# Reordered ends of both attentions, with the layernorm's normalisation on ScalarE, in a two-layer gated cross-attention kernel

## Chip, cores and metric

One core of a Trainium2 chip. The metric is the device time of one execution in microseconds, as the median of several runs.

## What is computed

Two layers, each a gated cross-attention and a gated feed-forward network (FFN), on `x` of 4 batches x 256 rows x 512 columns and a context of 4 x 64 x 512, all in float32:

```
x = x + tanh(g_xattn[0]) * L0_xattn(layernorm(x), ctx)   # 32 heads of 128, 4 key/value heads, keys: ctx and x
x = x + tanh(g_ffn[0])   * L0_ffn(layernorm(x))          # (silu(x Wg' ag) * (x Wu' au)) Wd' ad, inner 1376
x = x + tanh(g_xattn[1]) * L1_xattn(layernorm(x), ctx)   # 32 heads, 8 key/value heads, keys: ctx; rmsnorm of q and k, mask
x = x + tanh(g_ffn[1])   * L1_ffn(layernorm(x))          # (silu(x Wg') * (x Wu')) Wd', inner 1792
layernorm(x) = (x - mean(x)) / sqrt(var(x) + 1e-5)       # along a row
```

## The kernel before

`x` lies in SBUF as 8 tiles of 128 rows (`x_sb`); a batch is two tiles. For precision each float32 operand of a product is split into a rounded part (`_hi`) and the rest (`_lo`). ScalarE copies an accumulator or a weight chunk to `_hi`, VectorE (or GpSimd, for weights) subtracts it to get `_lo`, and TensorE makes three products in place of one (two where a weight is float16). Each engine has its own instruction list, written by hand as Python functions with the prefixes `pe_` (TensorE, PE), `ac_` (ScalarE, ACT), `ve_` (VectorE, DVE), `po_` (GpSimd, POOL); SyncE issues weight chunks into a ring of 4 stages in a fixed order, each after the stage's last reader. Semaphores alone order the engines, and an engine runs its own list strictly in order. PSUM has eight banks of 128 x 512, named `bank_s` (0, 1), `bank_o`, `bank_t` (0 to 2), `bank_a`, `bank_b`.

Layernorm of a batch `b` before stage `k`: `ve_ln_stats` (L392: two row statistics, their aggregates, the variance `ln_var`), `po_ln` (L403: power -0.5 on GpSimd, `ln_rstd`), `ve_ln_norm` (L408: subtract the mean, multiply by `ln_rstd`, two tiles, on VectorE), `pe_ln` (eight transposes into two banks), `ac_ln` (copy to `xT_hi`), `ve_ln_lo` (`xT_lo`). k = 1 precedes FFN 0, k = 3 FFN 1.

Attention 0 goes over 4 key/value heads; for each, 16 units of one batch and two query heads. A unit i has `pe_q`, four `pe_scores`, `ve_max`, `ac_exp`, `po_dup` (GpSimd copies a part of the probabilities), three `pe_pT` transposes with `ac_pT`/`ve_pT`, `pe_pv`, `ac_o`/`ve_o` (to `oT_hi`, `oT_lo`), and `pe_wo` in two halves, each two banks, which `ve_add0` adds to `x_sb`. `ve_gain` makes the factor of the add. The last head's units 12 to 15 are the hand-written `pe_tail0`, `ac_tail0`, `ve_tail0`, `po_tail0` (L624, L807, L923, L1019). `pe_tail0_ffn` runs `pe_wo` of unit 15 after the first gate/up step of FFN 0.

Attention 1 goes over 8 heads of keys with 4 query heads each, a unit is one batch, and a pass of the loop has 8 units. A unit has `pe_q1` in two parts, `pe_s1` in two parts (scores and squares of q), `ve_s1`, then on GpSimd the rms power `po_rms`, two logit operations, after `ve_log_max` the subtraction, `ac_exp1`, `ve_rec1`, `po_norm1` (to `prob1n`), then `pe_p1T` (transposes), `ac_p1T`/`ve_p1T`, and `pe_o1` in two halves onto one bank, each added by `ve_add1`. `pe_vw` multiplies v by the output weights, four times per pair of units, into one bank, with `ac_vw`/`ve_vw`. The last pass is written out with the same unit functions (`pe_unit1` and its fellows with `last`), and the layernorm of batches 0 and 1 hangs on its units 6 and 7.

An FFN goes twice (512 rows each) over its 128-wide slices. A step has `pe_gu` (gate and up, 4 chunks of 128 rows, 512 columns), `ac_silu`, `ve_h`, `pe_down` (onto four banks over the whole half). `pe_ffn` begins once `xT_lo` of batches 0 and 1 is there; step 0 of `pe_down` follows the second `pe_gu`, as soon as the attention's last adds are done (`x_done`). Two lines set it:

```
            pe.wait_ge(l_lo, NT * k + NT // 2)
            pe_gu(pe, n, 0, 0)
```

## Time and profile before

| | before |
|---|---|
| median of 3 runs | 1586.78 us (1585.9 to 1587.21) |
| profiled execution, its own time | 1584.82 us |
| its span | 1583.0 us |
| mean granted TensorE clock | 0.992 |
| PE busy | 1530.9 us (97%) |
| DVE busy | 1052.2 us (66%) |
| ACT busy | 802.1 us (51%) |
| POOL busy | 514.6 us (33%) |

A time of a row is microseconds from the start of the span. A granted clock of 1.00 is 2.4 GHz and 0.50 is 1.2 GHz. "[4.10 <-DVE oT_lo L897]" says that the engine had been idle for 4.10 us until VectorE's `oT_lo` released it. PEld is TensorE's loading of weights, which runs beside its products.

### The profile page before, as it was taken

The numbers are of one execution on the slowest core, as the hardware profiler recorded it, in microseconds if no ns is written. First come the engines' busy times: TensorE is split into PE (matmuls) and PEld (weight loads), VectorE is DVE, ScalarE is ACT, GpSimd is POOL, SyncE is SP. The second block draws the span as 40 slices with busy tenths as digits, with TensorE's granted clock in tenths as the row PEclk, the third lists the DMA queues.
The fourth block names the chain that finished last, engine by engine and source line by source line (L and its number), as shares of the span: only waits on it lengthen the run. The fifth ranks groups of instructions, "written<-read, shape, count | busy, mean of one in ns | idle before, by whom it ended". The sixth has DMA issues, their size and how long they took to land.

```text
span 1583.0 us, 24806 instructions
## 1 busy us (share of the span) xinstructions
PE 1530.9 (97%) x8472; PEld 1310.2 (83%) x8472; DVE 1052.2 (66%) x2286; ACT 802.1 (51%) x1602; POOL 514.6 (33%) x373
## 2 busy tenths in 40 slices
PE   6999999999999999999899999999999999979998
PEld 5788887888788888888688787899999999957887
DVE  5677667776677676877741525888888888864232
ACT  4455455554455545555343334656666666535443
POOL 3111111111112111111244445667766776530000
PEclk9999999999999999999999999999999999989999
DMA  6000100000000000000022334011111211002222
GB/s 195 1 28 28 41 28 16 28 32 23 30 27 28 14 15 27 28 21 14 27 89 91 97 99 137 28 55 54 53 40 40 66 40 28 11 14 70 70 70 87
DMA packets 102492, 74.60 MB, mean 47 GB/s; under 512 B 33904, under 2 KB 89200, under 8 KB 102384
## 3 DMA queue, kind: packets, MB, share of 16 engines
q1 hardware_dynamic: 102384, 73.23, 15.6%
q8 instruction: 59, 0.97, 0.2%
q14 instruction: 49, 0.40, 0.1%
HBM read 71.12 MB, written 2.10 MB: 46 GB/s over the span
## 4 chain that ended last, share of the span: by engine, by line
PE 66%; issue 22%; DVE 6%; POOL 5%; ACT 1%; DMA 0%; SPq 0%; POOLq 0%; DVEq 0%; ACTq 0%
PE bank_a L453 14%; PE bank_s L453 11%; PE bank_t L1374 6%; PE bank_b L453 5%; PE bank_t L1087 5%; PE bank_s L1332 3%; PE bank_s L495 3%; PE bank_b L563 3%; PE bank_t L1363 2%; PE bank_t L563 2%; PE bank_t L536 2%; PE bank_t L453 2%; PE bank_b L1087 2%; POOL wq_lo L986 1%; POOL wo_lo L986 1%
## 5 line engine op out<-in xcount | busy, mean ns | idle before, releaser
L1005 POOL TENSOR_TENSOR prob<-prob,ones 128x256 f32<-128x256 f32 x64 | 39.2, 613 | 618.0 <-ACT prob L726 618.0
L726 ACT ACTIVATE prob<-bank_s,nmax 128x320 f32<-128x320 f32 x256 | 132.7, 523 | 131.1 <-DVE nmax L854 131.1
L453 PE MATMUL bank_a<-xT_hi,wq_hi 128*128 128x512 f32 (+1 forms) x512 | 179.6, 351 | 1.1 <-DVE qT_lo L864 1.1
L453 PE MATMUL bank_a<-xT_lo,wq_hi 128*128 128x512 f32 (+1 forms) x512 | 173.6, 339 | 0.0
L453 PE MATMUL bank_a<-xT_hi,wq_lo 128*128 128x512 f32 (+1 forms) x512 | 173.2, 338 | 0.0
L772 ACT ACTIVATE pT_hi<-bank_t 128x512 fp32r<-128x512 f32 x188 | 106.0, 597 | 106.1 <-PE bank_t L536 101.2
L854 DVE TENSOR_REDUCE nmax<-bank_s 128x1 f32<-128x320 f32 x256 | 115.7, 486 | 32.2 <-PE bank_s L495 32.2
L453 PE MATMUL bank_s<-xT_lo,gu_hi 128*128 128x512 f32 x300 | 118.7, 396 | 0.0
L453 PE MATMUL bank_s<-xT_hi,gu_hi 128*128 128x512 f32 x300 | 118.7, 396 | 0.0
L882 DVE SCALAR_TENSOR_TENSOR x_sb<-bank_b,gain,x_sb 128x512 f32<-128x512 f32 x128 | 95.2, 743 | 24.5 <-PE bank_b L563 24.4
L536 PEld LDWEIGHTS bank_t<-ident,prob 128*128 128x128 f32 x752 | 89.8, 141 | 24.8 <-issue 6.8
L536 PE MATMUL bank_t<-ident,prob 128*128 128x128 f32 x752 | 104.8, 275 | 5.6 <-issue 4.8
L453 PEld LDWEIGHTS bank_a<-xT_hi,wq_lo 128*128 128x128 f32 x512 | 96.9, 189 | 12.0
L453 PEld LDWEIGHTS bank_a<-xT_lo,wq_hi 128*128 128x128 f32 x512 | 96.5, 188 | 9.9
L453 PEld LDWEIGHTS bank_a<-xT_hi,wq_hi 128*128 128x128 f32 x512 | 96.6, 189 | 9.1 <-DVE qT_lo L864 1.6
L889 DVE TENSOR_TENSOR pT_lo<-bank_t,pT_hi 128x512 fp32r<-128x512 f32 x124 | 85.8, 692 | 24.0 <-ACT pT_hi L772 22.1
L882 DVE SCALAR_TENSOR_TENSOR x_sb<-bank_t,gain,x_sb 128x512 f32<-128x512 f32 x128 | 95.1, 743 | 0.5 <-PE bank_t L563 0.5
L897 DVE TENSOR_TENSOR oT_lo<-bank_s,oT_hi 128x512 fp32r<-128x512 f32 x62 | 42.9, 692 | 73.3 <-ACT oT_hi L776 73.3
L1672 DVE TENSOR_TENSOR vw_lo<-bank_t,vw_hi 64x512 fp32r<-64x512 f32 x128 | 87.6, 684 | 2.0
L1144 ACT ACTIVATE h_hi<-h 128x512 fp32r<-128x512 f32 x50 | 31.6, 632 | 112.4 <-DVE h L1183 60.3
L986 POOL TENSOR_TENSOR gu_lo<-stage,gu_hi 128x1024 fp32r<-128x1024 f32 x22 | 52.7, 2396 | 106.4 <-ACT gu_hi L1121 106.4
L1483 ACT ACTIVATE vw_hi<-bank_t 64x512 fp32r<-64x512 f32 x128 | 75.7, 591 | 12.2 <-PE bank_t L1363 9.8
(279 smaller groups left out, 4618.8 us busy)
## 6 DMA issues: line engine op xcount, KB each, us to landing
stage<-in_wq SPq DMA_DIRECT2D x16, 512.0 KB, 3.7
stage<-in_wo SPq DMA_DIRECT2D x16, 512.0 KB, 3.7
stage<-in_wq1T SPq DMA_DIRECT2D x16, 512.0 KB, 3.6
stage<-in_wo1T SPq DMA_DIRECT2D x16, 512.0 KB, 3.7
stage<-in_wg0T SPq DMA_DIRECT2D x22, 256.0 KB, 3.0
stage<-in_wu0T SPq DMA_DIRECT2D x22, 256.0 KB, 3.4
stage<-in_wd0T SPq DMA_DIRECT2D x22, 256.0 KB, 3.4
stage<-in_wg1T SPq DMA_DIRECT2D x28, 128.0 KB, 2.3
```

Source lines behind the costliest of these rows:

```text
L453: mm = pe.matmul(out_ap, a(c), b(c), start=first and c == chunks[0] and n == 0, stop=last and c == chunks[-1] and n == len(passes) - 1)
L536: mm = pe.transpose(pT_bank_of(i, step, last)[:, j * P:(j + 1) * P], pT_chunk(i, j, c), ident[:, :])
L563: mm = pe.matmul(wo_bank[c][:, :], o[:, q0:q0 + P], w[:, par, hh, :], start=n == 0, stop=n == 2)
L726: ac.activation(prob[:, i % 2, j, 0:KVL0], bank_s[j % 2][:, 0:KVL0], ACT.Exp, bias=nmax[:, j:j + 1], accum_out=rsum[:, i % 2, j:j + 1]).th ...
L772: ac.activation(pT_hi[:, PT_ORDER[step], :], pT_bank_of(i, step, last)[:, :], ACT.Copy).then_inc(a_thi, 1)
L854: ve.tensor_reduce(nmax[:, j:j + 1], bank_s[j % 2][:, 0:KVL0], AX_X, ALU.max, negate=True).then_inc(a_max, 1)
L882: ve.scalar_tensor_tensor(out=x_sb[:, t, :], in0=wo_bank[c][:, :], scalar=gain[:, i % 2, j:j + 1], in1=x_sb[:, t, :], op0=ALU.mult, op1=AL ...
L889: ve.tensor_tensor(pT_lo[:, c, :], bank[:, :], f32(pT_hi[:, c, :]), ALU.subtract).then_inc(a_tlo, 1)
L986: po.tensor_tensor(dst, src, f32(hi), ALU.subtract).then_inc(done, 1)
L1087: mm = pe.matmul(ffn_acc[q][:, :], t[h][:, par, q * P:(q + 1) * P], t[w][:, par, :], start=f == 0 and k == 0, stop=f == nf - 1 and k == le ...
L1374: mm = pe.matmul(o1_bank[:, :], p[:, hp, c * P:(c + 1) * P], w[:, i // 2 % 2, i % 2, hp, :], start=hp == 0 and k == 0, stop=hp == 1 and k ...
L1672: ve.tensor_tensor(vw_lo[rows, a, b, c, :], w1_bank[rows, :], f32(vw_hi[rows, a, b, c, :]), ALU.subtract).then_inc(b_wlo, 1)
```

## The change

Four things change, and the loops between the tails stay as they are.

1. For k = 1 and 3, batches 0 and 1, ScalarE normalises (`ac_ln_norm`): Identity with scale `ln_rstd` and bias `ln_bias` = -mean x rstd, which GpSimd makes with two small multiplications around its power (`po_ln_bias`).
2. The first two gate/up steps of each FFN are each cut into two halves of 256 columns, one per batch (`pe_gu_half`); a half does its `xT_hi` products before it waits for `xT_lo`. The halves stand among the last `pe_wo` or `pe_o1`. FFN 1 gets other banks (`ffn_g`, `ffn_u`, `ffn_acc`), and the layernorm's transposes too.
3. The tail of attention 0 is reordered on all four engines.
4. The last four units of attention 1 get lists of their own (`pe_tail1`, `ac_tail1`, `ve_tail1`, `po_tail1`), with a second buffer for `p1T` in odd units, and the last two `pe_o1` with their adds stand after the halves (`pe_tail1_last`, `ve_tail1_last`).

The diff, cut to its core:

```diff
-ffn_g, ffn_u = [bank_s[0], bank_s[1]], [bank_o, bank_a]
-ffn_acc = [bank_t[0], bank_t[1], bank_t[2], bank_b]
+ffn_g = [(bank_s[0], bank_s[1]), (bank_a, bank_s[0])]
+ffn_u = [(bank_o, bank_a), (bank_b, bank_s[1])]
+ffn_acc = [(*bank_t, bank_b), (*bank_t, bank_o)]
...
+def po_ln_bias(po, k, b, nmean_done):
+    po.wait_ge(l_var, BATCH * k + b + 1)
+    po.tensor_tensor(ln_bias[:, 2 * b:2 * b + 2], ln_mv[:, 2 * b:2 * b + 2, 0], neg_one[:, 0:2],
+                     ALU.mult).then_inc(l_nmean, 1)
+    po_ln(po, k, b)
+    po.wait_ge(l_nmean, nmean_done)
+    po.wait_ge(l_rstd, BATCH * k + b + 1)
+    po.tensor_tensor(ln_bias[:, 2 * b:2 * b + 2], ln_bias[:, 2 * b:2 * b + 2], ln_rstd[:, 2 * b:2 * b + 2],
+                     ALU.mult).then_inc(l_bias, 1)
+def ac_ln_norm(ac, k, b, bias_done):
+    ac.wait_ge(l_bias, bias_done)
+    if b > 0:
+        ac.wait_ge(l_xn, NT * k + 2 * b)
+    for t in (2 * b, 2 * b + 1):
+        ac.activation(ln_out[:, t % 4, :], x_sb[:, t, :], ACT.Identity, bias=ln_bias[:, t:t + 1],
+                      scale=ln_rstd[:, t:t + 1]).then_inc(l_xn, 1)
...
-    pe_pT(pe, g, 15, 0, True)
+    for step in range(3):
+        pe_pT(pe, g, 15, step, True)
     pe_wo(pe, g, 14, 0)
     pe.wait_ge(a_exp, 4 * KV0 * UNITS0 + 2)
-    pe_ln(pe, 1, 0, ln1_banks)
-    pe_pT(pe, g, 15, 1, True)
-    pe_pT(pe, g, 15, 2, True)
-    pe.wait_ge(l_lo, NT + 2)
-    pe_ln(pe, 1, 1, ln1_banks)
+    pe.wait_ge(a_tlo, 3 * KV0 * UNITS0 - 2)
+    pe_ln(pe, 1, 0, ln1_banks[0])
     pe_wo(pe, g, 14, 1)
     pe_pv(pe, g, 15, True)
 def pe_tail0_ffn(pe, g):
+    pe.wait_ge(l_hi, NT + 2)
+    pe_gu_half(pe, 0, 0, 0, 0, NT + 2)
     pe_wo(pe, g, 15, 0)
+    pe_gu_half(pe, 0, 1, 1, 0, NT + 2)
+    pe_ln(pe, 1, 1, ln1_banks[1])
     pe_wo(pe, g, 15, 1)
+    pe.wait_ge(l_hi, NT + 4)
+    pe_gu_half(pe, 0, 0, 0, SEQ, NT + 4)
+    pe_gu_half(pe, 0, 1, 1, SEQ, NT + 4)
...
-        ac_pT(ac, g, i + 1, 0, True)
+        for step in range(3):
+            ac_pT(ac, g, i + 1, step, True)
+        ac_exp(ac, g, i + 2, 2)
+        ac_exp(ac, g, i + 2, 3)
         if i == 12:
             ac.wait_ge(a_q, KV0 * UNITS0)
             ac_gu(ac, 0, 0, 0, 0, 0)
-        ac_exp(ac, g, i + 2, 2)
-        ac_exp(ac, g, i + 2, 3)
-        ac_pT(ac, g, i + 1, 1, True)
-        ac_pT(ac, g, i + 1, 2, True)
+    ac_ln_norm(ac, 1, 0, 1)
     ac_o(ac, g, 14, True)
-    ac_pT(ac, g, 15, 0, True)
-    ac_ln(ac, 1, 0, ln1_banks)
-    ac_pT(ac, g, 15, 1, True)
-    ac_pT(ac, g, 15, 2, True)
-    ac_ln(ac, 1, 1, ln1_banks)
+    for step in range(3):
+        ac_pT(ac, g, 15, step, True)
+    ac_ln(ac, 1, 0, ln1_banks[0])
+    ac_gu(ac, 0, 1, 1, 0, 0)
     ac_o(ac, g, 15, True)
-    ac_gu(ac, 0, 1, 1, 0, 0)
+    ac_ln_norm(ac, 1, 1, 2)
+    ac_ln(ac, 1, 1, ln1_banks[1])
...
 def ve_tail0(ve, g):
+    def x1(t):
+        x_after[1](ve, t)
     ve_gain(ve, g, 12)
     for i in (12, 13):
         ve_o(ve, g, i, True)
         ve_max(ve, g, i + 2, 0)
         ve_max(ve, g, i + 2, 1)
+        if i == 13:
+            ve_ln_sums(ve, 0, x1)
+            ve_ln_sums(ve, 1, x1)
         ve_pT(ve, g, i + 1, 0, True)
         ve_add0(ve, g, i, 0, 0)
         ve_add0(ve, g, i, 0, 1)
-        ve_gain(ve, g, i + 1)
         ve_max(ve, g, i + 2, 2)
         ve_max(ve, g, i + 2, 3)
         ve_pT(ve, g, i + 1, 1, True)
         ve_pT(ve, g, i + 1, 2, True)
+        ve_gain(ve, g, i + 1)
         if i == 13:
-            ve_ln_stats(ve, 1, 0, lambda t: x_after[1](ve, t))
+            ve_ln_var(ve, 1, 0)
         ve_add0(ve, g, i, 1, 0)
-        ve_add0(ve, g, i, 1, 1)
-    ve_ln_stats(ve, 1, 1, lambda t: x_after[1](ve, t))
+        if i == 12:
+            ve_add0(ve, g, i, 1, 1)
     ve_o(ve, g, 14, True)
-    ve_ln_norm(ve, 1, 0)
+    ve_add0(ve, g, 13, 1, 1)
     ve_pT(ve, g, 15, 0, True)
     ve_add0(ve, g, 14, 0, 0)
     ve_add0(ve, g, 14, 0, 1)
-    ve_ln_lo(ve, 1, 0, ln1_banks)
-    ve_ln_norm(ve, 1, 1)
-    ve_gain(ve, g, 15)
     ve_pT(ve, g, 15, 1, True)
     ve_pT(ve, g, 15, 2, True)
-    ve_ln_lo(ve, 1, 1, ln1_banks)
+    ve_ln_lo(ve, 1, 0, ln1_banks[0])
     ve_add0(ve, g, 14, 1, 0)
     ve_add0(ve, g, 14, 1, 1)
+    ve_gain(ve, g, 15)
     ve_o(ve, g, 15, True)
-    for hh in range(2):
-        for c in range(TB):
-            ve_add0(ve, g, 15, hh, c)
+    ve_ln_stats(ve, 1, 1, x1)
+    ve_add0(ve, g, 15, 0, 0)
+    ve_add0(ve, g, 15, 0, 1)
+    ve_ln_lo(ve, 1, 1, ln1_banks[1])
+    ve_add0(ve, g, 15, 1, 0)
+    ve_add0(ve, g, 15, 1, 1)
...
 def po_tail0(po, g):
     po_dup(po, g, 14)
     po_gu(po, 0, 0)
+    po_ln_bias(po, 1, 0, 1)
     po_dup(po, g, 15)
-    po_ln(po, 1, 0)
-    po_ln(po, 1, 1)
     po_gu(po, 1, 1)
+    po_ln_bias(po, 1, 1, 2)
...
+def pe_gu_half(pe, n, m, ms, c0, lo_done):
+    t, s = ffn_t[n], F[n]
+    pe.wait_ge(s["gu_lo" if n == 0 else "gu_hi"], m + 1)
+    pe.wait_ge(s["h"], m + 1)
+    cols = slice(c0, c0 + SEQ)
+    w_hi = ["gu_hi"] + ["gu_lo"] * (n == 0)
+    both = ((0, ffn_g[n][ms % 2], s["gate"]), (1, ffn_u[n][ms % 2], s["up"]))
+    for w, bank, _ in both:
+        for c in range(KC):
+            for k, name in enumerate(w_hi):
+                pe.matmul(bank[:, cols], t[name][:, ms % 2, w, c, :], xT_hi[:, c, cols],
+                          start=c == 0 and k == 0, stop=False)
+        if w == 0:
+            pe.wait_ge(l_lo, lo_done)
+    for w, bank, done in both:
+        for c in range(KC):
+            mm = pe.matmul(bank[:, cols], t["gu_hi"][:, ms % 2, w, c, :], xT_lo[:, c, cols],
+                           start=False, stop=c == KC - 1)
+        if c0:
+            mm.then_inc(done, 1)
...
-def pe_ffn(pe, n, x_done, after_first=lambda eng: None):
-    k = 2 * n + 1
-    pe.wait_ge(l_lo, NT * k + NT // 2)
-    pe_gu(pe, n, 0, 0)
-    after_first(pe)
+def pe_ffn(pe, n, x_done, begin):
+    begin(pe)
...
     pe_o1(pe, jj, i, 0)
-    if last and i >= 6:
-        if i == 7:
-            pe.wait_ge(l_lo, 3 * NT + 2)
-        pe_ln(pe, 3, i - 6, ln3_banks)
     if ahead2:
...
+def pe_tail1(pe, jj):
+    pe_p1T(pe, jj, 4, True)
+    pe_s1(pe, jj, 6, 0)
+    pe_vw(pe, jj, 3, 0)
+    pe_q1(pe, jj, 7, 0)
+    pe_o1(pe, jj, 4, 0)
+    pe_s1(pe, jj, 6, 1)
+    pe_vw(pe, jj, 3, 1)
+    pe_q1(pe, jj, 7, 1)
+    pe_s1(pe, jj, 7, 0)
+    pe_p1T(pe, jj, 5, True)
+    pe_o1(pe, jj, 4, 1)
+    pe_vw(pe, jj, 3, 2)
+    pe_o1(pe, jj, 5, 0, p1T_odd)
+    pe_vw(pe, jj, 3, 3)
+    pe_o1(pe, jj, 5, 1, p1T_odd)
+    pe_s1(pe, jj, 7, 1)
...
+def pe_tail1_ffn(pe, jj):
+    pe.wait_ge(b_add, 2 * BATCH * KV1 - 1)
+    pe_ln(pe, 3, 0, ln3_banks[0])
+    pe_p1T(pe, jj, 6, True)
+    pe_o1(pe, jj, 6, 0)
+    pe.wait_ge(l_hi, 3 * NT + 2)
+    pe_gu_half(pe, 1, 0, 0, 0, 3 * NT + 2)
+    pe_o1(pe, jj, 6, 1)
+    pe.wait_ge(b_add, 2 * BATCH * KV1)
+    pe_gu_half(pe, 1, 1, 1, 0, 3 * NT + 2)
+    pe_ln(pe, 3, 1, ln3_banks[1])
+    pe_p1T(pe, jj, 7, True)
+    pe.wait_ge(l_hi, 3 * NT + 4)
+    pe_gu_half(pe, 1, 0, 0, SEQ, 3 * NT + 4)
+    pe_gu_half(pe, 1, 1, 1, SEQ, 3 * NT + 4)
+def pe_tail1_last(pe, jj):
+    for c in range(TB):
+        pe_o1(pe, jj, 7, c, p1T_odd)
+    pe.wait_ge(b_acc, 1 + 2 * BATCH * KV1)
...
+def ac_tail1(ac, jj):
+    ac_p1T(ac, jj, 4)
+    ac_cross(ac, jj, 6, 0)
+    ac_vw(ac, jj, 3, 0)
+    ac_exp1(ac, jj, 5)
+    ac_q1(ac, jj, 7, 0)
+    ac_cross(ac, jj, 6, 1)
+    ac_vw(ac, jj, 3, 1)
+    ac_q1(ac, jj, 7, 1)
+    ac_cross(ac, jj, 7, 0)
+    ac_p1T(ac, jj, 5, p1T_odd)
+    ac_vw(ac, jj, 3, 2)
+    ac_exp1(ac, jj, 6)
+    ac_gu(ac, 1, 0, 0, 0, 0)
+    ac_ln_norm(ac, 3, 0, 3)
+    ac_vw(ac, jj, 3, 3)
+    ac_ln(ac, 3, 0, ln3_banks[0])
+    ac_cross(ac, jj, 7, 1)
+    ac_p1T(ac, jj, 6)
+    ac_gu(ac, 1, 1, 1, 0, 0)
+    ac_ln_norm(ac, 3, 1, 4)
+    ac_ln(ac, 3, 1, ln3_banks[1])
+    ac_exp1(ac, jj, 7)
+    ac_p1T(ac, jj, 7, p1T_odd)
...
+def ve_tail1(ve, jj):
+    def x3(t):
+        x_after[3](ve, t)
+    ve_log_max(ve, jj, 5)
+    ve_p1T(ve, jj, 4)
+    ve_s1(ve, jj, 6, 0)
+    ve_rec1(ve, jj, 5)
+    ve_vw(ve, jj, 3, 0)
+    ve_q1(ve, jj, 7, 0)
+    ve_s1(ve, jj, 6, 1)
+    ve_add1(ve, jj, 4, 0)
+    ve_vw(ve, jj, 3, 1)
+    ve_q1(ve, jj, 7, 1)
+    ve_ln_sums(ve, 0, x3)
+    ve_p1T(ve, jj, 5, p1T_odd)
+    ve_add1(ve, jj, 4, 1)
+    ve_log_max(ve, jj, 6)
+    ve_ln_sums(ve, 1, x3)
+    ve_ln_var(ve, 3, 0)
+    ve_vw(ve, jj, 3, 2)
+    ve_add1(ve, jj, 5, 0)
+    ve.wait_ge(b_var, nth(jj, 7))
+    ve_s1(ve, jj, 7, 0)
+    ve_rec1(ve, jj, 6)
+    ve_vw(ve, jj, 3, 3)
+    ve_add1(ve, jj, 5, 1)
+    ve_ln_lo(ve, 3, 0, ln3_banks[0])
+    ve_p1T(ve, jj, 6)
+    ve_s1(ve, jj, 7, 1)
+    ve_ln_stats(ve, 3, 1, x3)
+    ve_add1(ve, jj, 6, 0)
+    ve_log_max(ve, jj, 7)
+    ve_add1(ve, jj, 6, 1)
+    ve_rec1(ve, jj, 7)
+    ve_ln_lo(ve, 3, 1, ln3_banks[1])
+    ve_p1T(ve, jj, 7, p1T_odd)
+def ve_tail1_last(ve, jj):
+    for c in range(TB):
+        ve_add1(ve, jj, 7, c)
...
+def po_tail1(po, jj):
+    po_log_sub(po, jj, 5)
+    po_norm1(po, jj, 5)
+    po_rms(po, jj, 6)
+    po_log_rms(po, jj, 6)
+    po_log_mask(po, jj, 6)
+    po_log_sub(po, jj, 6)
+    po_ln_bias(po, 3, 0, 3)
+    po_norm1(po, jj, 6)
+    po_rms(po, jj, 7)
+    po_ln_bias(po, 3, 1, 4)
+    po_log_rms(po, jj, 7)
+    po_log_mask(po, jj, 7)
+    po_log_sub(po, jj, 7)
+    po_norm1(po, jj, 7)
...
     ac_attn1(ac)
-    ac_ffn(ac, 1, lambda eng: eng.wait_ge(b_acc, 1 + 2 * BATCH * KV1))
+    ac_ffn(ac, 1, lambda eng: eng.wait_ge(b_wlo, 4 * BATCH * KV1))
...
     pe_ffn(pe, 0, lambda eng: eng.wait_ge(a_acc, 4 * KV0 * UNITS0 + 2), lambda eng: pe_tail0_ffn(eng, KV0 - 1))
     pe_attn1(pe)
-    pe_ffn(pe, 1, lambda eng: eng.wait_ge(b_acc, 1 + 2 * BATCH * KV1))
+    pe_ffn(pe, 1, lambda eng: pe_tail1_last(eng, KV1 // 2 - 1), lambda eng: pe_tail1_ffn(eng, KV1 // 2 - 1))
```

## Rows read from the trace of the kernel before

**Rows 1.** Windows of both ends: PE, PEld, DVE, ACT, POOL busy; PEclk, DMA, GB/s.
```profile
738.00:790.00 52.00, 44.28 (x216) 35.31 (x215) 37.51 (x74) 22.45 (x51) 9.22 (x8) 0.93 0.07 19
1370.00:1425.00 55.00, 43.96 (x230) 37.04 (x229) 38.28 (x104) 23.10 (x39) 19.52 (x17) 0.88 0.04 10
```

**Rows 2.** Waits of PE, whole span: total us, times, longest us.
```profile
PE bank_t L1374 <- DVE p1T_lo L1637: 7.5, 3, 4.8
...
PE bank_t L1374 <- DVE x_sb L1678: 4.5, 3, 2.8
PE bank_b L563 <- DVE oT_lo L897: 4.1, 1, 4.1
...
PE bank_s L453 <- POOL wv_lo L986: 2.2, 1, 2.2
```

**Rows 3.** Timeline, end of attention 0: start, duration, engine, line, [idle before].
```profile
755.18 0.50 PE L547 MATMUL bank_s<-pT_hi,v_hi 128*128 128x512 f32 x1 [0.95 <-ACT pT_hi L772]
...
767.84 0.17 DVE L400 TENSOR_SCALAR ln_var<-ln_mv 128x2 f32<-128x2 f32 x1
...
771.58 0.80 PE L563 MATMUL bank_b<-wo_hi,oT_hi 128*128 128x512 f32 x1 [4.10 <-DVE oT_lo L897]
...
796.72 0.40 PE L1087 MATMUL bank_t<-wd_hi,h_hi 128*128 128x512 f32 x1
```

**Rows 4.** Timeline, end of attention 1, as rows 3.
```profile
1374.69 0.60 PE L1347 MATMUL bank_t<-ident,prob1n 128*128 128x128 f32 x4
...
1400.18 0.68 DVE L1637 TENSOR_TENSOR p1T_lo<-bank_t,p1T_hi 128x512 fp32r<-128x512 f32 x1
...
1408.15 0.55 PE L1374 MATMUL bank_t<-vw_hi,p1T_hi 128*128 128x512 f32 x1 [2.78 <-DVE x_sb L1678]
...
1413.88 0.50 PE L1374 MATMUL bank_t<-vw_hi,p1T_hi 128*128 128x512 f32 x1 [2.20 <-DVE p1T_lo L1637]
...
1426.70 0.39 PE L1087 MATMUL bank_t<-wd_hi,h_hi 128*128 128x512 f32 x1
```

**Rows 5.** Windows of 1 us, columns as rows 1.
```profile
770.00:771.00 1.00, 0.00 (x0) 0.00 (x0) 0.96 (x5) 0.00 (x0) 0.00 (x0) 0.58 0.00 0
776.00:777.00 1.00, 1.00 (x7) 1.00 (x6) 0.81 (x2) 0.60 (x1) 0.00 (x0) 0.51 0.00 0
977.00:978.00 1.00, 0.00 (x0) 0.00 (x0) 0.96 (x2) 0.82 (x2) 1.00 (x1) 1.00 0.57 145
1415.00:1416.00 1.00, 1.00 (x6) 0.82 (x5) 0.39 (x2) 0.00 (x0) 0.00 (x0) 0.64 0.66 148
```

**Rows 6.** Windows, `project` alone: 24 products of 256, then 24 of 512.
```profile
1376.78:1379.66 2.88, 2.88 (x24) 2.83 (x23) 1.00 0.01 3
782.30:787.90 5.60, 5.59 (x24) 4.32 (x23) 1.00 0.04 10
```

**Rows 7.** Groups of POOL: shapes, count, busy us, mean ns, idle before.
```profile
L1780 POOL TENSOR_TENSOR q_rms<-q_var,neg_half 128x8 f32<-128x8 f32 x32 | 52.9, 1654 | 37.1 <-DVE q_var L1654 35.6
...
L1794 POOL TENSOR_TENSOR logit<-logit,mask_sb 128x512 f32<-128x512 f32 x32 | 41.2, 1286 | 2.3
L1005 POOL TENSOR_TENSOR prob<-prob,ones 128x256 f32<-128x256 f32 x64 | 39.2, 613 | 618.0 <-ACT prob L726 618.0
L1804 POOL TENSOR_TENSOR prob1n<-prob,rinv 128x512 f32<-128x512 f32 x32 | 33.4, 1044 | 53.0 <-DVE rinv L1666 53.0
...
L405 POOL TENSOR_TENSOR ln_rstd<-ln_var,neg_half 128x2 f32<-128x2 f32 x16 | 11.6, 730 | 47.8 <-DVE ln_var L400 47.7
```

**Rows 8.** Groups of DVE and of ACT, columns as rows 7.
```profile
L1648 DVE SCALAR_TENSOR_TENSOR bank_s<-bank_s,ident 128x128 f32<-128x128 f32 x256 | 66.6, 322 | 5.3 <-ACT logit L1497 5.2
...
L413 DVE TENSOR_SCALAR ln_out<-x_sb,ln_mv,ln_rstd 128x512 f32<-128x512 f32 x32 | 15.8, 542 | 3.2 <-POOL ln_rstd L405 3.0
...
L1144 ACT ACTIVATE h_hi<-h 128x512 fp32r<-128x512 f32 x50 | 31.6, 632 | 112.4 <-DVE h L1183 60.3 <-DVE h L1187 52.1
```

**Rows 9.** Timeline, FFN 0: a small VectorE operation beside GpSimd's `gu_lo`.
```profile
800.51 1.28 DVE L400 TENSOR_SCALAR ln_var<-ln_mv 128x2 f32<-128x2 f32 x1
```

82 lines of the change are left out of this document (43 added, 39 removed).

## The prediction

> **What bounds the kernel now.** I read the page's engine shares first (TensorE 97% busy), then the windows by stage, the waits of TensorE, and the timeline of the two stretches in which it idles. TensorE is busy nearly everywhere, so only what it loses can be won back. It loses at the ends of the two attentions: 7.7 us idle in 52 us with a mean granted clock of 0.93, and 11.0 us idle in 55 us with 0.88 [rows 1]. Its longest waits are there: for `p1T_lo` (7.5 us in 3), for `x_sb` behind one output bank (4.5 in 3), for `oT_lo` (4.1 in 1) [rows 2]. In attention 0 VectorE does the layernorm's statistics (`ln_var` at 767.84) before `oT_lo` of unit 14, and the projection `pe_wo` 14 starts only at 771.58, after 4.10 us of idleness [rows 3]. In attention 1, `p1T_lo` of unit 6 at 1400.18 stands behind statistics and a maximum; waits of 2.78 and 2.20 us follow [rows 4]. The idleness costs twice: the granted clock falls to its lower level (1.2 of 2.4 GHz) at 770.4, when TensorE had done nothing for some 3 us (771.58 less 4.10), and it is still there at 777 [rows 3, 5].
>
> **Common measure.** A product of 512 columns takes 5.60/24 = 0.233 us, one of 256 takes 2.88/24 = 0.120 [rows 6]. I take 1.4 us for a projection of 6 products (`pe_wo` half, `pe_o1`), 0.45 for four transposes (0.60 in the row less what the next overlaps [rows 4]), 0.7 for `pe_vw` (3 products), 0.95 for half of `pe_s1` (8 products of 256).
>
> **The price of the halves.** The first two gate/up steps become 96 products of 256 columns in FFN 0 and 64 in FFN 1, where 48 and 32 of 512 stood: 160 x 0.120 - 80 x 0.233 = 0.5 us more, all on TensorE's path.
>
> **Attention 0, to the start of `pe_down` 0, which was 796.72 [rows 3].** (a) ScalarE's `pT` copies now stand ahead of the last two exponentials of a unit. The product at 755.18 had waited 0.95 for such a copy [rows 3]; its twin at unit 14 did the same. I get `pe_pv` 13 done 1.4 us earlier; `pe_pv` 14, whose start follows VectorE's adds, starts 1.6 earlier and has no inner wait, and is done at 763.9 instead of 767.0. (b) Then a new chain. `ln_var` of batch 0 follows VectorE's `gain` 14, at about 764.2. GpSimd waits for it, and `po_dup` 15 is queued behind; ScalarE waits for GpSimd, and `oT_hi` 14 is queued behind that. GpSimd: negated mean, power, bias. The power of 128x2 takes 0.73 [rows 7]. No row has a multiplication of 128x2: 0.61 for 256 elements and 1.04 for 512 [rows 7] give 0.18 by a straight line, the power of equal shape gives 0.73; I take 0.19, as multiplications lie on that line. With hand-overs 1.3 us (up to 2.4), so 765.5. Two normalisations on ScalarE: an SBUF copy of this size takes 0.63 [rows 8], overlapped 1.2 for two. I know no row with both a scale and a bias vector from SBUF, and take up to 1.5. `oT_hi`, `oT_lo` add 0.6 + 0.7: `pe_wo` 14 starts at 767.9 instead of 771.58. Meanwhile `po_dup` (0.61) ends at 766.1, so TensorE idles 2.2 us before `pe_pT` 15, and 0.5 us after it. (c) From there I find all operands ready: `pe_wo` 14 2.8, two sets of transposes 1.8, `pe_pv` 15 1.85, halves 11.5, `pe_wo` 15 2.8: 20.8 us, so `pe_down` starts at 788.7. The `gu_lo` of step 2 is cut after `h_hi` 0 and is done at 791.0 where TensorE wants it at 791.5: covered, by 0.5 us. Gain 8.0 us at full clock.
>
> **Attention 1, from 1374.69 to `pe_down` 0 at 1426.70, 52.0 us [rows 4].** The work in it is: `pe_q1` 2 x 2.9, four `pe_p1T` 1.8, four `pe_s1` halves 3.8, four `pe_vw` 2.8, eight `pe_o1` 11.2, transposes 1.8, halves 64 x 0.120 = 7.7: 34.9 us. Waits that I find by walking all five queues in their new order: 1.7 before `pe_vw` 3,3 (one bank, VectorE clears `vw` 3,2 behind the statistics); 2.5 before `pe_o1` 6,0, for `p1T_lo` 6, which now stands behind `ve_s1` 7,0 (four operations of 0.32 a part, overlapped, and a sum: 1.4 [rows 8]), `vw` 3,3, an add and `ve_ln_lo`; 0.7 before `pe_o1` 6,1; 3.3 before `pe_p1T` 7; and 0.8 twice at the very end, where `pe_o1` 7,1 and `pe_down` each wait for an add of 0.7 on the single output bank with nothing between. The 3.3 is a softmax chain: `ve_s1` 7,1 ends about 1401.0, then GpSimd's power 1.65, bias of batch 1 1.2, two operations 1.04 + 1.29, maximum 0.7, subtraction 1.04, exponential 0.6, sum and reciprocal 0.9, normalisation 1.04 [rows 7], hand-overs 0.6: 1411.1, while TensorE is free at 1407.8. Sum 34.9 + 9.8 = 44.7, with 0.5 of small steps 45.2: `pe_down` at 1419.9. Gain 6.8 us at full clock. `ve_h` 0 stands ahead of the last adds on VectorE and ends at 1416.9, covered by the last halves; without that cover it costs up to 1 us.
>
> The weight chunks are released by copies that move little, and SyncE's issues lie beside it; nothing is charged for DMA. The later stages are unchanged and move as a whole, since VectorE's `h` 1 keeps its distance to `pe_down` 0.
>
> **Clock.** After the wait of 2.78 and the 2.20 up to 1413.88 the clock fell again (0.64 in 1415 to 1416), while one of 2.2 us at 976.7 left it at full [rows 2, 4, 5]. So a wait of 2.2 us may go either way and one of 3.3 most likely costs. A fall doubled the price of some 2.7 us of work in attention 0 (the 6.6 us at the lower level, of which 3 idle [rows 5]). I charge half of 2.4 us to attention 0 and 2.5 us to attention 1; both can be nothing and both can be 4.
>
> **Two rules of the Trainium skill.** VectorE normalises a tile in 0.54 us, ScalarE's copy of one takes 0.63 [rows 8]. "ScalarE: Activation LUTs", Rules for kernel authors, sends additions and multiplications to VectorE and not to ScalarE; counted by engine time alone the change would lose 0.2 us a batch. By the queues it does not hold here, since VectorE is what the projections wait for.
> A small VectorE `tensor_scalar` beside GpSimd's `gu_lo` took 1.28 us [rows 9], against 0.17 in the row at 767.84 [rows 3]. "GPSIMD Engine Reference", Specifications, says that both share their SBUF interfaces, which the row bears out. In the new order `gain` 13 (at 755.0) falls between `po_dup` 14 (to 754.9) and `gu_lo` 0 (from 755.25), by 0.3 us; if it slips, VectorE stands for up to 2.4 us, and pays it on the path. That is in the second rival.
>
> **How the time follows.** The profiled execution took 1584.8 us, 1.8 of it around the span of 1583.0, and lies 2.0 under the median of 1586.8; I take differences and apply them to the median. Gain (8.0 - 1.2) + (6.8 - 2.5) = 11.1 us: 1575.7. Measurement of this kernel can tell about 0.2% (3.2 us) from no change.
>
> **Rivals.**
> - *The clock holds* (0.22): no fall, or only beside waits; 14.8 us gained, 1572. For it: the 2.2 us at 976.7. Against: the 3.3 us wait.
> - *The new queueing eats half* (0.20): GpSimd's small multiplications cost 0.7 each (+1.1), `gain` 13 is caught under `gu_lo` (+2.4), and VectorE, busy without a break from 1389 to 1403 in my walk, is later by 2 more: 1581. Against it: the straight line of the multiplications.
> - *Nothing gained* (0.05): TensorE's loss moves into the softmax chain of unit 7 and the dup of unit 15 in full, 1585.
> - *Slower* (0.04): the lower clock stays. After the new wait of 2.2 us 20.8 us of work follow in attention 0, after that of 1.7 us some 18 in attention 1, and each microsecond of it at half clock costs one more. It decides from 14.8 us on; with half of the 39 at the lower level the time is 1586.8 - 14.8 + 19.6 = 1591.6. Against: the fall at 770.4, the longest there is, ended after 6.6 us [rows 5].
> - The forecast itself has 0.49. Its own bounds: attention 0 gains 4.5 to 8.5, attention 1 2.0 to 7.5.
>
> The range goes from 1571, where all works and a little more, to 1583, past the second rival. Faster than 0.2% under the median: 0.91; within: 0.05; slower: 0.04.
>
> **What would show it.** `pe_down` 0 some 7 and then another 4 us earlier against the starts of the tails; `pe_pv` 13 and 14 without an inner wait; one wait of about 2.2 us at `pe_pT` 15 put down to `po_dup`; about 3 us at `pe_p1T` 7 put down to `prob1n`; two adds of 0.8 before `pe_down` in FFN 1; no new table load on ScalarE. I am wrong if TensorE waits on ScalarE's `xT_hi` before the halves, if a step 2 waits for `gu_lo`, or if the mean clock of the tails is below 0.88.

## The result and the profile after

The changed kernel takes 1569.08 us (median of 4 runs, 1567.44 to 1570.07), the kernel before 1586.34 us beside it (4 runs): ratio 0.989, 95% interval 0.9878 to 0.9903, faster by 17.3 us. The forecast was 1575.7 with a range of 1571 to 1583. The direction was right and the gain was 6 us larger than forecast. The profiled execution took 1568.96 us, span 1567.1, mean granted clock 0.995; the one of before lay 1.5 us under its median, this one at its own, so the profiles differ by 15.9 us.

The page of the changed kernel: the span, busy time of each engine, TensorE's busy tenths and its granted clock in 40 slices.

```profile
span 1567.1 us, 24981 instructions
...
PE 1521.4 (97%) x8552; PEld 1308.2 (83%) x8552; DVE 1049.4 (67%) x2278; ACT 807.8 (52%) x1610; POOL 517.0 (33%) x382
...
PE   6999999999999999999999999999999999979998
...
PEclk9999999999999999999999999999999999989999
```

TensorE does 80 more products than before and is busy 9.5 us less (1530.9 before). That is the first sign of something beside the waits: removed idleness does not shorten busy time. Part of it is the clock, at the ends of the attentions (columns as in [rows 1], the same windows):

```profile
738.00:790.00 52.00, 48.69 (x300) 42.29 (x299) 38.26 (x74) 28.27 (x59) 12.16 (x13) 1.00 0.08 21
1370.00:1425.00 55.00, 46.31 (x251) 39.38 (x250) 35.38 (x90) 27.19 (x44) 15.81 (x18) 0.91 0.13 32
```

The clock stays full through the end of attention 0 (0.93 before) and does not in that of attention 1 (0.91; before 0.88). The waits of TensorE over the whole span (total us, times, longest), where [rows 2] had 7.5, 4.5 and 4.1 us (the rows ahead of these are waits at the kernel's start and one that the profile puts down to no engine, as before):

```profile
...
PE bank_t L1409 <- POOL prob1n L1963: 3.3, 1, 3.3
PE bank_t L1436 <- DVE x_sb L1801: 2.3, 3, 1.1
...
PE bank_t L1436 <- DVE p1T_lo L1760: 2.0, 1, 2.0
PE bank_t L565 <- POOL prob L1045: 1.7, 1, 1.7
...
PE bank_t L1425 <- DVE vw_lo L1795: 1.4, 1, 1.4
...
PE bank_b L592 <- DVE oT_lo L931: 0.7, 1, 0.7
```

The same as a timeline of TensorE (start, duration, line, operation, idle before), both ends, where [rows 3, 4] are those of before:

```profile
765.00 1.09 PE L565 MATMUL bank_t<-ident,prob 128*128 128x128 f32 x8 [1.71 <-POOL prob L1045]
...
767.19 0.50 PE L592 MATMUL bank_b<-wo_hi,oT_hi 128*128 128x512 f32 x1 [0.66 <-DVE oT_lo L931]
...
787.66 0.44 PE L1148 MATMUL bank_t<-wd_hi,h_hi 128*128 128x512 f32 x1
...
1002.38 0.60 PE L1409 MATMUL bank_t<-ident,prob1n 128*128 128x128 f32 x4
...
1362.68 0.60 PE L1409 MATMUL bank_t<-ident,prob1n 128*128 128x128 f32 x4
...
1380.25 0.50 PE L1425 MATMUL bank_t<-wo_hi,v_hi 128*128 128x512 f32 x1 [1.35 <-DVE vw_lo L1795]
...
1387.00 0.50 PE L1436 MATMUL bank_t<-vw_hi,p1T_hi 128*128 128x512 f32 x1 [2.05 <-DVE p1T_lo L1760]
...
1388.88 1.06 PE L1127 MATMUL bank_a<-xT_hi,gu_hi 128*128 128x256 f32 x4
...
1399.54 1.11 PE L1409 MATMUL bank_t<-ident,prob1n 128*128 128x128 f32 x4 [3.34 <-POOL prob1n L1963]
...
1411.21 0.50 PE L1148 MATMUL bank_t<-wd_hi,h_hi 128*128 128x512 f32 x1 [0.84 <-DVE x_sb L1801]
```

The first transposes of `prob1n` in attention 1 and those that open its end are the anchors that the table below needs; the one of before that [rows 4] lacks is

```profile
1010.44 0.60 PE L1347 MATMUL bank_t<-ident,prob1n 128*128 128x128 f32 x4
```

Each stage is the distance of two starts of TensorE: the wait of 0.4 us in unit 12 of attention 0's last head (745.09 before, 744.27 after), `pe_down` 0, the first and the fourth-last transposes of `prob1n`, the first `pe_down` of FFN 1, the last product.

| stage, us | before | after | gain | forecast |
|---|---|---|---|---|
| start and attention 0 to unit 12 | 745.09 | 744.27 | 0.82 | 0 |
| end of attention 0 | 51.63 | 43.39 | 8.24 | 8.0 - 1.2 |
| FFN 0 | 213.72 | 214.72 | -1.00 | 0 |
| attention 1, loop | 364.25 | 360.30 | **3.95** | 0 |
| end of attention 1 | 52.01 | 48.53 | 3.48 | 6.8 - 2.5 |
| FFN 1 | 152.03 | 151.56 | 0.47 | 0 |

The gains add up to 15.96. The 0.82 us of the first row is no effect of the change: that stage has the same instructions in every kernel of this document, and in the nine profiles whose operands do not lie at multiples of 128 bytes it took from 743.88 to 747.88 us. The largest miss is in a loop in which the change has not altered an instruction. There 24 query products of 256 columns take 2.81 us, alone in a window as those of [rows 6], which took 2.88:

```profile
1364.77:1367.58 2.81, 2.81 (x24) 1.00 0.01 3
```

Over the loop, starts lie 120 ns apart before and 117 after. Some 1,350 such products make about 4 us.

### The profile page after: what moved, and what is told of

It reads as the page before. It is cut to its first block, busy times and chain, and to the rows that moved or that the text cites. A ratio compares the mean times of both kernels' runs of the same rounds, so it can differ in the third digit from the quotient of the medians.

```text
span 1567.1 us, 24981 instructions
## 1 busy us (share of the span) xinstructions
PE 1521.4 (97%) x8552; PEld 1308.2 (83%) x8552; DVE 1049.4 (67%) x2278; ACT 807.8 (52%) x1610; POOL 517.0 (33%) x382
## 3 DMA queue, kind: packets, MB, share of 16 engines
q1 hardware_dynamic: 102384, 73.23, 15.9%
## 4 chain that ended last, share of the span: by engine, by line
PE 66%; issue 21%; POOL 6%; DVE 4%; ACT 1%; DMA 0%; SPq 0%; POOLq 0%; DVEq 0%; ACTq 0%
PE bank_a L482 14%; PE bank_s L482 8%; PE bank_b L482 7%; PE bank_t L1436 5%; PE bank_t L1148 5%; PE bank_s L1391 3%; PE bank_s L524 3%; PE bank_b L592 2%; PE bank_t L1425 2%; PE bank_t L592 2%; PE bank_t L565 2%; PE bank_t L482 2%; POOL wq_lo L1026 2%; POOL wo_lo L1026 1%; PE bank_s L579 1%
## 5 line engine op out<-in xcount | busy, mean ns | idle before, releaser
L482 PE MATMUL bank_s<-xT_hi,gu_hi 128*128 128x512 f32 x224 | 88.6, 396 | 0.0
L482 PE MATMUL bank_s<-xT_lo,gu_hi 128*128 128x512 f32 x224 | 88.5, 395 | 0.0
```

The costliest lines, as they stand in the source:

```text
L482: mm = pe.matmul(out_ap, a(c), b(c), start=first and c == chunks[0] and n == 0, stop=last and c == chunks[-1] and n == len(passes) - 1)
```

## The experiments

What differs for those products? The change declares two small tensors, `ln_bias` (32 bytes a partition) and `neg_one` (8, with alignment 32), ahead of the operands. So every operand of both attentions and both FFNs, except `xT`, `cT` and `ident`, lies 64 bytes further on in SBUF. "32 past" or "96 past" below is how far such an operand starts behind a multiple of 128 bytes. Each set below ran on one chip beside the kernel before; a gain stands against the median of that set (1585.35, 1585.59, 1585.14 and 1585.98 us).

### The two tensors alone, and the change without them

The kernel before with the two declarations and nothing else:

```diff
+        ln_bias = sb(ctx, "ln_bias", [P, NT])
         neg_half = sb(ctx, "neg_half", [P, NT])
         ones = sb(ctx, "ones", [P, 1])
+        neg_one = sb(ctx, "neg_one", [P, 2])
```

> The kernel before, with nothing changed but the two small tensors of the change declared (not used), so that every tensor behind them lies 64 bytes further on. The traces show attention 1, whose code is the same in both kernels, 4.0 us shorter in the changed one, in products of 256 columns that follow each other at 117 instead of 120 ns. Theory A (the place of the operands in SBUF sets it): 4 us faster than before, some 1582, with the products of pe_q1 at 117 ns. Theory B (it is the place or the history of the instructions, or chance): the same as before, 1586 within 1.

Measured: 1581.40 us (9 runs, 1579.83 to 1584.2), ratio 0.9977 (0.9967 to 0.9987): 3.95 us gained by a program with the same instructions (2.1 to 5.2 by the interval). Its timeline of TensorE and the window of 24 query products:

```profile
1010.06 0.60 PE L1349 MATMUL bank_t<-ident,prob1n 128*128 128x128 f32 x4
...
1370.33 0.60 PE L1349 MATMUL bank_t<-ident,prob1n 128*128 128x128 f32 x4
```

```profile
1372.41:1375.22 2.81, 2.81 (x24) 1.00 0.01 3
```

The loop takes 360.27 us, all other stages within 0.6 of before.

The reverse, the changed kernel with the two tensors behind all others:

```diff
-        ln_bias = sb(ctx, "ln_bias", [P, NT])
-        neg_one = sb(ctx, "neg_one", [P, 2])
...
         r1.close()
+        beyond = ExitStack()
+        sb(beyond, "both_attentions", [P, 29600])
+        ln_bias = sb(beyond, "ln_bias", [P, NT])
+        neg_one = sb(beyond, "neg_one", [P, 2])
```

> The changed kernel, with its two small tensors put behind all others, so that the operands lie where they lay before. Theory A: 4 us slower than the changed kernel, 1573, with products of pe_q1 at 120 ns. Theory B: 1569 as the changed one, with 117 ns.

Measured: 1572.58 us (5 runs, 1571.81 to 1574.97), ratio 0.9924 (0.991 to 0.9937). The loop takes 364.23 us (1004.71 to 1368.94), as before. The placement alone takes 3.98 us from the loop, and undone it costs the loop 3.93: that is the 3.95 us that the table had no reason for.

This run also ran attention 1's end with the same instructions and the same waits as the changed kernel, but at the full clock. Its windows, then its timeline of TensorE:

```profile
1390.00:1400.00 10.00, 7.88 (x54) 6.93 (x53) 6.88 (x23) 4.31 (x7) 5.57 (x7) 1.00 0.12 26
1400.00:1410.00 10.00, 6.67 (x54) 6.30 (x53) 4.77 (x8) 5.23 (x9) 2.08 (x2) 1.00 0.06 15
```

```profile
1393.41 0.50 PE L1440 MATMUL bank_t<-vw_hi,p1T_hi 128*128 128x512 f32 x1 [2.06 <-DVE p1T_lo L1764]
...
1394.89 0.66 PE L1131 MATMUL bank_a<-xT_hi,gu_hi 128*128 128x256 f32 x4
...
1404.82 0.66 PE L1413 MATMUL bank_t<-ident,prob1n 128*128 128x128 f32 x4 [3.33 <-POOL prob1n L1967]
...
1414.07 0.51 PE L1152 MATMUL bank_t<-wd_hi,h_hi 128*128 128x512 f32 x1 [0.84 <-DVE x_sb L1805]
```

Four gate products take 0.66 us here and 1.06 in the changed kernel at 1388.88. The end of attention 1 takes 1414.07 - 1368.94 = 45.13 us against 48.53. So the fall of the clock costs 3.4 us there, and at the full clock the gain is 52.01 - 45.13 = 6.9 us. The places of the operands differ between the two, but they do little to this end: with the old order it takes 52.01 us at the one and 51.91 at the other. Nor does this version always keep its clock: its five executions have mean granted clocks of 0.998 (1571.8 and 1571.9 us), 0.996 (1572.6) and 0.995 (1574.6 and 1575.0), and only one of those at 0.998 has a trace.

### Each end alone

Each of these has the changed order in one attention, with the FFN start behind it, and the order of before in the other; the two tensors stay in both. In the first, FFN 1 begins with a whole `pe_gu` as before, in the second FFN 0 does. From the diff of the first against the changed kernel:

```diff
-        ln3_banks = ((bank_s[0], bank_b), (bank_o, bank_t[1]))
+        ln3_banks = (bank_a, bank_b)
...
+        def pe_begin1(pe):
+            pe.wait_ge(l_lo, NT * 3 + NT // 2)
+            pe_gu(pe, 1, 0, 0)
```

> Only the end of attention 0 and the start of FFN 0 changed, attention 1 and its end as before (with the 64 bytes of shift). My sum gave 8.0 us for this end at full clock; the change's trace shows 8.2 to the start of pe_down, of which 0.9 is given back in the step after. So 7.3 us: 1579. If the shift or the place of the code brings 4 us in attention 1: 1575. If the two ends depend on each other it is neither.

> Only the end of attention 1 and the start of FFN 1 changed. The forecast had 6.8 us at full clock and 4.3 net; the change's trace shows 3.9 us to the second pe_down. So 1582.5, and 1578.5 if the 4 us in the loop of attention 1 come with it. This and the run with the other end alone should add up to the whole change, 17.3 us, once the loop's 4 us are counted once.

Measured: attention 0's end alone 1573.74 us (5 runs, 1572.3 to 1577.8), ratio 0.9935 (0.9922 to 0.9949), 11.6 gained. Attention 1's end alone 1578.25 us (1577.6 to 1580.01), ratio 0.9955 (0.9942 to 0.9969), 7.1 gained. Less 3.95 each for the placement that is 7.7 and 3.1 us. The stages agree: end of attention 0 43.34 and 51.04 us, end of attention 1 51.90 and 48.60, loop 360.29 and 360.36. The ends act independently, and with 3.95 they make 14.7 of the 17.3 us; the rest is within the spread of these medians (the runs of the first span 5.5 us).

### Filling the waits of attention 1's end

```diff
+        def pe_fill(pe, bank, count):
+            for _ in range(count):
+                pe.matmul(bank[:, 0:SEQ], cT_hi[:, 0, 0:P], cT_hi[:, 1, :], start=True, stop=True)
...
+            pe_fill(pe, bank_a, 8)
             pe_vw(pe, jj, 3, 3)
...
             pe_p1T(pe, jj, 6, True)
+            pe.wait_ge(b_acc, 2 * nth(jj, 6) + 1)
+            pe_fill(pe, o1_bank, 14)
...
             pe_ln(pe, 3, 1, ln3_banks[1])
+            pe_fill(pe, t1_bank, 32)
```

> The changed kernel with 54 more products of 256 columns on TensorE, in three places of attention 1's end where it waits: 8 ahead of pe_vw 3,3, 14 ahead of pe_o1 6,0 and 32 after pe_ln(3, 1). Their banks are started anew by the products behind them, so the output stays as it is. At the 0.117 us that lies between such products in this kernel they take 0.9, 1.6 and 3.7 us, and the waits there are 1.35, 2.05 and 4.1 us (3.34 put down to prob1n, and the idle time before it). Theory A: the idle time is what lets the granted clock fall. In the changed kernel the stretch from the pe_o1 after the 2.05 us wait to the first down projection is 24.2 us with falls at 1388 and 1399; the version with the two small tensors behind all others ran the same instructions with the same waits at the full clock in 20.7 us. So the clock is full throughout and the total falls by 2 to 3.5 us, to about 1566. Theory B: the falls have another cause, or the softmax of unit 7 and not TensorE sets that stretch: 1568.5 to 1569.5. Theory C: the added products run past the ends of the waits and delay the chain: 1570 to 1571.

Measured: 1565.79 us (4 runs, 1565.42 to 1567.98), ratio 0.9879 (0.9863 to 0.9896). Windows:

```profile
1390.00:1400.00 10.00, 9.89 (x79) 9.44 (x78) 4.00 (x8) 3.90 (x7) 5.29 (x7) 1.00 0.01 2
1400.00:1410.00 10.00, 8.31 (x48) 6.73 (x47) 5.04 (x8) 6.54 (x10) 0.00 (x0) 1.00 0.21 52
```

The clock is full and the end takes 45.08 us, against 48.53, while every other stage is within 0.1 us of the changed kernel. By stages theory A holds: 3.45 us for 54 products that compute nothing. By totals the two intervals overlap (0.9879 and 0.989), so the totals alone would not show it. One profile each could be chance, but there are more in this document: of the seven with the new order and unfilled waits in this end, six fell and one, without the two tensors, did not; all three with the filling products kept the full clock. So idleness lets the clock fall but doesn't decide it alone.

### The halves undone in attention 0

```diff
-            pe.wait_ge(l_hi, NT + 2)
-            pe_gu_half(pe, 0, 0, 0, 0, NT + 2)
             pe_wo(pe, g, 15, 0)
-            pe_gu_half(pe, 0, 1, 1, 0, NT + 2)
             pe_ln(pe, 1, 1, ln1_banks[1])
             pe_wo(pe, g, 15, 1)
-            pe.wait_ge(l_hi, NT + 4)
-            pe_gu_half(pe, 0, 0, 0, SEQ, NT + 4)
-            pe_gu_half(pe, 0, 1, 1, SEQ, NT + 4)
+            pe.wait_ge(l_lo, NT + 4)
+            pe_gu(pe, 0, 0, 0)
+            pe_gu(pe, 0, 1, 1)
```

> The changed kernel with the halves of 256 columns undone in attention 0's end alone: pe_wo 15,0, the transposes of batch 1, pe_wo 15,1 in direct succession, then the two gate and up products of all 512 columns. Everything else as in the changed kernel. Theory A (the prediction's): the halves are what covers the chain x_sb, statistics, variance, reciprocal root, normalisation, transposes and xT copies of the second batch, about 6.5 us by the kernel before, of which pe_wo 15,1 still covers 1.4 and the first gate products part; the clock may fall besides. Total 1572 to 1575. Theory B: the gain in this end came from the earlier transposes of unit 15 and from ScalarE's normalisation, and the halves are worth only the 0.5 us wait they fill: 1568.5 to 1570.

Measured: 1572.63 us (4 runs, 1570.61 to 1573.6), ratio 0.9913 (0.9897 to 0.993). TensorE's timeline has the uncovered chain:

```profile
776.30 0.50 PE L592 MATMUL bank_b<-wo_hi,oT_hi 128*128 128x512 f32 x1 [1.73 <-DVE oT_lo L928]
...
780.02 1.14 PE L449 MATMUL bank_t<-ident,ln_out 128*128 128x128 f32 x6 [2.05 <-ACT ln_out L434]
```

The end takes 48.17 us, 4.8 more than with the halves, at the full clock. FFN 0 takes 213.81 us and so gives 0.9 of it back. Theory A holds: more than half of this end's gain is the cover that the halves give.

### VectorE normalises again, at both ends

```diff
-            ac_ln_norm(ac, 1, 0, 1)
...
+            ve_ln_norm(ve, 1, 0)
...
-            po_ln_bias(po, 1, 0, 1)
+            po_ln(po, 1, 0)
```

and so for the other three batches.

> The changed kernel with the normalisations of both attention ends back on VectorE (two tensor_scalar of 0.54 us each for a batch), without GpSimd's two small multiplications. Theory A: ScalarE's part is worth little in attention 0, where VectorE has room (1569.5 to 1571 in all), because the order on TensorE hides the layer norm of batch 0; in attention 1 VectorE is busy over 90% of the time and 1 to 2 us come back. Theory B: the move to ScalarE carries a good part of the gain: 1573 or more. Theory C: ScalarE's pair, 1.52 us behind its own queue against 1.08 on VectorE, costs as much as it gives: 1568 to 1569.5.

Measured: 1568.45 us (4 runs, 1565.76 to 1571.19), ratio 0.9887 (0.9867 to 0.9907): not to be told from the changed kernel. The stages differ: the end of attention 0 takes 42.03 us (1.4 less than with ScalarE), the end of attention 1 49.62 (1.1 more). TensorE's timeline in attention 0:

```profile
766.71 0.55 PE L565 MATMUL bank_t<-ident,prob 128*128 128x128 f32 x3 [1.23 <-POOL prob L1045]
...
788.49 0.44 PE L1148 MATMUL bank_t<-wd_hi,h_hi 128*128 128x512 f32 x1
...
1363.28 0.60 PE L1409 MATMUL bank_t<-ident,prob1n 128*128 128x128 f32 x4
...
1388.51 0.50 PE L1436 MATMUL bank_t<-vw_hi,p1T_hi 128*128 128x512 f32 x1 [2.07 <-DVE p1T_lo L1758]
```

The 0.66 us before `pe_wo` 14 has gone. In attention 1 the clock fell in this profile too, so 1.1 us is not all order. Up to the `pe_o1` behind the wait of 2.07 us the clock was full in both, and there this version takes 25.23 us (1388.51 - 1363.28) against 24.32 (1387.00 - 1362.68): 0.9 us belong to the order. The totals can't settle the sum of both ends: two of the four executions took 1565.8 and 1566.3 us at mean clocks of 0.998 and 0.997, two 1570.6 and 1571.2 at 0.994. By the median theory C is the nearest; by stages A's mechanism is right for attention 1 and had the wrong sign for attention 0.

### Operands at multiples of 128 bytes

```diff
         neg_half = sb(ctx, "neg_half", [P, NT])
+        sb(ctx, "pad", [P, 8])
         ones = sb(ctx, "ones", [P, 1])
```

> The changed kernel with 32 bytes per partition of padding after the two small tensors: every operand of both attentions and both feed-forwards then starts 96 bytes later than in the kernel before, at a multiple of 128 bytes. The kernel before has them at 32 bytes past a multiple of 128 and its query projections at 120 ns a product; the changed kernel at 96 past it, 117 ns. Theory A: what counts is where the operands stand within 128 bytes, and an aligned start is no worse than 96 past: 117 ns or less, total 1565 to 1570. Theory B: it is the distance in bytes to the tensors ahead of the shift (xT_hi, xT_lo, cT), in steps finer than 64: anything from 117 to 120 ns, total 1569 to 1573.

Measured: 1562.87 us (4 runs, 1561.96 to 1563.34), ratio 0.9857 (0.9841 to 0.9874). The loop of attention 1 is back at 364.09 us with its query products 120 ns apart, but FFN 0 takes 211.11 us (214.72 in the changed kernel) and FFN 1 148.05 (151.56):

```profile
1407.72 0.49 PE L1149 MATMUL bank_t<-wd_hi,h_hi 128*128 128x512 f32 x1 [0.85 <-DVE x_sb L1802]
...
1555.77 0.39 PE L1149 MATMUL bank_s<-wd_hi,h_lo 128*128 128x512 f32 x1
```

Gate products of 512 columns start 227 ns apart, in the changed kernel 233 to 234. The total came out 2 us below theory A's range, but its mechanism missed: it wanted the query products at 117 ns or less, and they went back to 120, as theory B allowed. There is no single best offset for all stages.

The kernel before with 96 bytes of padding at the same place, so that its operands lie where the aligned version has them:

```diff
+        sb(ctx, "pad", [P, 24])
         ones = sb(ctx, "ones", [P, 1])
```

> The kernel before with 96 bytes per partition of padding ahead of its operands, which so begin at multiples of 128 bytes; no instruction is changed. Theory A: placement acts independently of the change: attention 0 wins some 2 us, each feed-forward 3.5 us, attention 1's query projections stay at 120 ns, total 1576 to 1578. Theory B: what the aligned version won belongs to the changed kernel (its clock, its order): 1583 to 1586.

Measured: 1573.20 us (4 runs, 1572.99 to 1574.5), ratio 0.9928 (0.9911 to 0.9944), 11.9 us gained by padding alone, 3 more than theory A forecast. FFN 0 took 210.45 us (213.72), FFN 1 148.39 (152.03), attention 0 to unit 12 742.73 (745.09), its end 50.44 (51.63), the loop 364.10. The end of attention 1 took 50.69 us (52.01), the largest part beyond the forecast together with attention 0's end; how much of that is clock wasn't separated. The 742.73 us of the first stage are outside its spread at the other places (743.88 to 747.88), and the other four profiles with aligned operands, 741.51 to 743.16, are too. So placement acts without the change, and here it is worth more than two thirds of what the whole change brought.

### One operand moved, and the step within 256 bytes

As the aligned version, but `wq1_hi` and `wq1_lo` lie 96 bytes past a multiple of 128; everything behind them, and FFN 1's buffers with it, had to move by 128:

```diff
+        sb(r1, "pad_wq1", [P, 24])
         wq1_hi = sb(r1, "wq1_hi", [P, 2, KC, 2 * HD], F32R)
...
+        sb(r1, "pad_wo1", [P, 8])
         wo1_hi = sb(r1, "wo1_hi", [P, GH1, DM], F32R)
...
-        ffn_t = [ffn_buffers(0, ("hi", "lo")), ffn_buffers(1, ("hi",), behind=2 * VW + K1 + 3 * Q1 + 4 * L1)]
+        ffn_t = [ffn_buffers(0, ("hi", "lo")), ffn_buffers(1, ("hi",), behind=2 * VW + K1 + 3 * Q1 + 4 * L1 + 32)]
```

> The changed kernel with its operands at multiples of 128 bytes (the 32 bytes of padding as in the aligned version), but wq1_hi and wq1_lo alone, the stationary operands of attention 1's query projections, at 96 past such a multiple: 96 bytes of padding ahead of them, 32 behind. The places measured so far: 96 past in the 64-byte shift alone and in the changed kernel, 117 ns a product; 32 past in the kernel before, 120 ns; 0 in the aligned version, 119 to 120 ns. Theory A: the place of this one operand sets the spacing of these products, and the feed-forward products keep their 225 to 230 ns. Then attention 1's loop wins the 3.9 us that the 64-byte shift alone won, and the total is about 1559. Theory B: it is the place of another tensor of that region (kq, vw, xT against them): the projections stay at 120 ns and the total at 1562 to 1563.5.

Measured: 1564.48 us (4 runs, 1563.28 to 1565.64), ratio 0.9868 (0.9852 to 0.9884). Neither theory's total. The query products came to 118 ns and the loop to 361.77 us, 2.3 of the 3.9 forecast. That `wq1`'s own place is the larger part of the effect is not shown by this alone, as everything behind it moved too; the last version below shows it. FFN 1, whose buffers had moved by 128 bytes, took 1559.19 - 1408.39 = 150.80 us instead of 148.05, with the `xT_hi` products of `pe_gu` 237 ns apart:

```profile
1408.39 0.50 PE L1151 MATMUL bank_t<-wd_hi,h_hi 128*128 128x512 f32 x1 [0.84 <-DVE x_sb L1804]
...
1559.19 0.39 PE L1151 MATMUL bank_s<-wd_hi,h_lo 128*128 128x512 f32 x1
```

The same places with the 54 filling products, and VectorE normalising in attention 0 alone (ScalarE keeps attention 1):

```diff
-            ac_ln_norm(ac, 1, 0, 1)
...
+            ve_ln_norm(ve, 1, 0)
...
+            pe_fill(pe, t1_bank, 32)
```

> The same placement, with the 54 filling products in attention 1's end, and in attention 0's end alone the normalisation back on VectorE. By the traces: the placement 1559 (theory A of the run beside it). The end of attention 1 from its pe_o1 6,1 wait to the first down projection took 28.9 us in the aligned version, where the clock fell for a short stretch, and 27.5 with the filling products: 1.3. With VectorE's normalisation the end of attention 0 from its 0.40 us wait to the first down projection took 42.0 us against 43.4: 1.4. If the three are independent: 1556 to 1557. If the filling products or the earlier layer norm only move waits: 1558.5 to 1560.

Measured: 1559.99 us (4 runs, 1559.28 to 1561.45), ratio 0.9845 (0.9828 to 0.9861). The starting point was 1564.5, not 1559; from there 4.5 us were gained, where 2.7 had been forecast: end of attention 0 42.29 us (1.3 less), end of attention 1 45.23 (3.5 less, since the version beside it had lost more clock than the aligned one).

At last the same with FFN 1's buffers, and all behind `wq1`, another 128 bytes further, 256 from the aligned version:

```diff
-        ffn_t = [ffn_buffers(0, ("hi", "lo")), ffn_buffers(1, ("hi",), behind=2 * VW + K1 + 3 * Q1 + 4 * L1 + 32)]
+        ffn_t = [ffn_buffers(0, ("hi", "lo")), ffn_buffers(1, ("hi",), behind=2 * VW + K1 + 3 * Q1 + 4 * L1 + 64)]
...
-        sb(r1, "pad_wo1", [P, 8])
+        sb(r1, "pad_wo1", [P, 40])
```

> The version before it (aligned operands, wq1 at 96, filling products, VectorE's normalisation in attention 0) with the buffers of feed-forward 1 another 128 bytes further, 256 bytes from where the aligned version has them. In the aligned version feed-forward 1 took 148.05 us from its first down projection to the last product, with gate products 227 ns apart; with its buffers 128 bytes further, still at a multiple of 128, it took 150.8 us, the products of xT_hi at 237 ns. Theory A: the place counts within 256 bytes, so that 256 bytes further is as good as the first place: feed-forward 1 takes 148.1 us and the total is 1557 to 1557.5. Theory B: only the first place was good, or the loss came with wq1's own padding: 150.8 us again and 1560.

Measured: 1556.83 us (5 runs, 1555.94 to 1557.49), ratio 0.9815 (0.9801 to 0.9828): theory A. FFN 1 takes 148.08 us:

```profile
995.95 0.60 PE L1412 MATMUL bank_t<-ident,prob1n 128*128 128x128 f32 x4
...
1357.20 0.60 PE L1412 MATMUL bank_t<-ident,prob1n 128*128 128x128 f32 x4
...
1402.46 0.50 PE L1151 MATMUL bank_t<-wd_hi,h_hi 128*128 128x512 f32 x1 [0.84 <-DVE x_sb L1812]
...
1550.54 0.39 PE L1151 MATMUL bank_s<-wd_hi,h_lo 128*128 128x512 f32 x1
```

The loop of attention 1 takes 361.25 us, 2.8 less than in the aligned version. Against that one only `wq1` lies at another place within 256 bytes, so its own place makes the larger part of the difference of 3.8 us between the aligned and the changed kernel; the query products start 117 ns apart.

This version is 12.3 us faster than the changed kernel (1569.08) and 29.2 faster than the kernel before beside it. Its page:

```profile
span 1554.8 us, 25084 instructions
...
PE 1516.7 (98%) x8606; PEld 1314.5 (85%) x8606; DVE 1051.0 (68%) x2282; ACT 804.8 (52%) x1606; POOL 516.1 (33%) x378
...
PEclk9999999999999999999999999999999999999999
```

It does 54 products more than the changed kernel and TensorE is busy 4.7 us less.

## Why the prediction was wrong, point by point

**The step that failed** is the sentence "the later stages are unchanged and move as a whole". Their instructions are, their operands' places in SBUF aren't: attention 1's loop took 3.95 us less, shown by the two tensors alone (3.95 in the median, 3.98 in the loop) and by taking them away. Without it the time would have been about 1573, inside the range, and the version without it measured 1572.58. No view of the profile of before could give that number; what could have been seen is that the diff declares tensors ahead of all operands, and that [rows 6] is a price measured at one placement. The same sentence let FFN 0 move as a whole, and it took 1.0 us more (below).

**Attention 0's order, 8.0 us at the full clock: right, 8.24.** A part of the 8.24 is the clock in that one profile of before and not the order: with the two tensors alone the old order took 51.08 us, its clock low for a shorter time (0.93 in 770 to 795, against 0.86 before), and against that the gain is 7.7. The inner waits of `pe_pv` 13 and 14 are gone. The wait before `pe_pT` 15 was 1.71 us (2.2 forecast), the one before `pe_wo` 14 0.66 (0.5), `pe_down` 0 came at 787.66 (788.7 forecast, for a stage that began 0.82 later). The multiplications of GpSimd took 0.20 us (0.19), its power 0.73, but ScalarE's two normalisations 1.5 us, the upper of the two values weighed, not 1.2. The groups by line (shapes, count, busy us, mean ns, idle before):

```profile
L421 POOL TENSOR_TENSOR ln_bias<-ln_mv,neg_one 128x2 f32<-128x2 f32 x4 | 0.8, 197 | 8.8 <-DVE ln_var L410 8.7
L426 POOL TENSOR_TENSOR ln_bias<-ln_bias,ln_rstd 128x2 f32<-128x2 f32 x4 | 0.8, 197 | 0.6
```

```profile
L434 ACT ACTIVATE ln_out<-x_sb,ln_bias,ln_rstd 128x512 f32<-128x512 f32 x8 | 6.1, 806 | 10.7 <-POOL ln_bias L426 10.7
```

**Clock, attention 0: 1.2 us charged, none paid.** The longest wait left there is 1.71 us, and the clock stayed full in all ten profiles of kernels with the new order of this end, the one without the halves among them; with the old order it fell in all four. The prediction's price of a fall held a slip: of the 6.6 us at the lower level from 770.4 on, 1.2 are idle (771.58 less 770.4) and not 3, and it is those 1.2 that give its 2.7 us of work. And the longest wait of before does not stand in the ends, as it had it, but at the kernel's start, 7.70 us for `ln_out`, which the change leaves alone.

**The wait of 2.2 us at 976.7, which "left it at full"**, was the prediction's case for a clock that holds. The changed kernel has the same wait before the same product, 2.20 us at 970.69, and there the clock fell. The 5 us from that product on, changed and before:

```profile
970.69:975.69 5.00, 5.00 (x29) 5.00 (x30) 4.93 (x5) 0.55 (x2) 5.00 (x2) 0.66 0.26 53
978.92:983.92 5.00, 5.00 (x41) 5.00 (x42) 4.93 (x5) 0.87 (x3) 5.00 (x2) 1.00 0.24 48
```

It fell there in ten of the fourteen profiles, always after 2.2 us. One profile of before could not tell how often a wait costs clock.

**Attention 1's order, 6.8 us at the full clock: right, 6.9** by the run that kept the clock. The waits came where the walk had put them: 1.35 before `pe_vw` 3,3 (1.7), 2.05 before `pe_o1` 6,0 (2.5), 3.34 before `pe_p1T` 7 (3.3), 0.84 twice (0.8 twice); only the 0.7 before `pe_o1` 6,1 was not there. **Clock: 2.5 charged, 3.4 paid**, so 3.48 us net where 4.3 were forecast. That is the price in the profiled execution; the fastest of the four, 1567.44 us at a mean clock of 0.997 against 0.994 to 0.995, paid less somewhere.

**FFN 0 gave back 1.0 us** that the forecast had not: TensorE now waits 0.74 us for `ln_out` of batch 2, which had been ready in time when the stage began 9 us later. With the halves undone, where it begins 6.4 us later than in the changed kernel, FFN 0 takes 213.81 us.

**The halves** cost 0.1 us, not 0.5: their products start 117 ns apart (eight `xT_hi` products at 1393.29, the next eight at 1394.23), and 160 x 0.117 is nearly 80 x 0.233. The 120 ns taken from [rows 6] was again a price of one placement. They cover 4.8 us in attention 0.

**VectorE or ScalarE.** The prediction set aside, "by the queues", the rule of the Trainium skill, "ScalarE: Activation LUTs", Rules for kernel authors, that additions and multiplications belong on VectorE. In attention 1, where VectorE is the late engine, the queues were right (0.9 us for ScalarE at the full clock); in attention 0 the engine that the rule names was the better (1.4 us for VectorE), and that by the queues too, because there the first batch's normalisation stood in ScalarE's queue ahead of the copy to `oT_hi` that TensorE wants. Over both ends the move is worth nothing that these runs can tell.

**The rivals.** "The clock holds" named 1572: it held in one end only. "The new queueing eats half" did not happen: `gain` 13 wasn't caught under `gu_lo`, and the small multiplications were cheap. "Slower" needed a lasting lower clock, and none was seen. None of the rivals had a change in unchanged code.

## What to carry to other kernels

When a diff declares, drops or resizes a buffer, the stages that it does not touch are no longer unchanged: compare the distance between starts of the same products before and after, and measure the bare declaration as a kernel of its own. In a kernel whose TensorE is 97% busy, tries with padding (here 32 to 96 bytes) belong before any reordering, one stage at a time, since a gain in one can be a loss in another. Whether a wait costs clock is not read from one profile: the same wait can do either. A move of work to an emptier engine is judged by whose queue the critical operation stands in at that place; the same move can be right in one end and wrong in the other.

## What the runs showed of the hardware

- The distance of products depends on where the operands lie in SBUF, by 2 to 4%, at the full clock and with no wait. Query products of 256 columns in attention 1: 120 ns with `wq1` 32 bytes past a multiple of 128, 117 to 118 at 96 past, 119 to 120 at 0. Gate products of 512 columns in FFN 1: 232 to 235 ns at 32 past, 233 to 234 at 96, 227 at 0 for places 256 bytes apart, but 237 for those of `xT_hi` (229 for those of `xT_lo`) at the place between. `xT_hi` itself starts at a multiple of 128 that is no multiple of 256, and so do the two good places. Which pair of addresses meets, and in what, isn't settled: `xT` was never moved.
- Idle time doesn't fix the clock. After the same wait of 2.2 us, before the same first product with `wv_hi` of attention 1, it fell to its lower level in ten profiles and stayed at 1.00 in four. With waits of 2.05 and 3.34 us the granted clock fell to its lower level in the changed kernel and cost 3.4 us; with waits of 2.06 and 3.33 in the same order it stayed at 1.00 in one profile of seven. With the waits filled it stayed at 1.00 in each of the three profiles taken.
- GpSimd multiplies 128x2 in 0.20 us where its power of the same shape takes 0.73; ScalarE's Identity of 128x512 with scale and bias vectors takes 0.80 us against 0.63 for the plain copy [rows 8].
